# Mixture-of-experts feed-forward on one core: rows scattered into expert slots instead of gathered, all shared steps ahead of the routed ones

**Profile.** How to read it: one execution, slowest core, us unless ns; L and a number is a source line. 1 busy time by engine, 2 the same in 40 slices (tenths; PEclk the granted TensorE clock), 3 DMA queues, 4 the chain that set the end, 5 groups by cost and what they waited for, 6 DMA issues and landing times.

```text
span 194.0 us, 3163 instructions
## 1 busy us (share of the span) xinstructions
PE 124.9 (64%) x798; PEld 112.0 (58%) x799; DVE 137.3 (71%) x381; ACT 100.8 (52%) x268; POOL 135.5 (70%) x154
## 2 busy tenths in 40 slices
PE   0044502245579129239999989998997888999700
PEld 0032200024559028139899989997996777889600
DVE  3579999999947989996988664564544433554495
ACT  3046566358589919608444565564644444565200
POOL 3246999399939998985587787777778777864200
PEclk9999999999999999957999999999999999999995
DMA  5990276699997000000031433233223333200396
GB/s 174 381 386 8 34 99 84 202 337 404 394 394 290 0 0 0 0 2 0 27 84 48 114 97 90 75 88 99 93 79 87 72 75 90 66 0 5 99 301 249
DMA packets 13468, 24.88 MB, mean 128 GB/s; under 512 B 2603, under 2 KB 7214, under 8 KB 13456
## 3 DMA queue, kind: packets, MB, share of 16 engines
q1 hardware_dynamic: 9392, 17.52, 25.3%
q0 software_dynamic: 4064, 7.22, 15.8%
HBM read 20.53 MB, written 6.16 MB: 138 GB/s over the span
## 4 chain that ended last, share of the span: by engine, by line
DVE 35%; PE 35%; issue 10%; DMA 9%; ACT 4%; POOL 4%; SPq 1%; DVEq 0%; POOLq 0%; ACTq 0%
PE bank L1044 16%; PE bank L945 4%; PE bank L1053 4%; DMA y_pairs<-mx_buf,mc_buf 4%; DMA r<-context_dram 3%; POOL r L428 3%; DVE r L667 3%; DVE x L856 2%; DVE mc_buf L675 2%; DMA lo_raw<-y_pairs 2%; PE bank L1065 2%; DVE r L625 2%; PE bank L1070 2%; PE bank L1069 2%; PE bank L1066 2%
## 5 line engine op out<-in xcount | busy, mean ns | idle before, releaser
L1044 PE MATMUL bank<-w_hi,xT_hi 128*128 (+1 forms) x94 | 35.7, 379 | 9.9 <-DVE xT_lo L693 9.9
L277 POOL TENSOR_TENSOR w_lo<-lo_raw,w_hi 128x352 fp32r<-128x352 f32 (+1 forms) x29 | 35.7, 1244 | 7.0 <-ACT stack_hi L466 6.2
L435 POOL DMA_INDIRECT y_pairs<-mx_buf,mc_buf x31 | 31.2, 1008 | 12.3 <-issue 8.8
L693 DVE TENSOR_TENSOR xT_lo<-bank,xT_hi 128x256 fp32r<-128x256 f32 x45 | 18.8, 421 | 28.8 <-ACT xT_hi L530 28.4
L428 POOL DMA_INDIRECT r<-t_rows,smalli x31 | 31.4, 1013 | 10.5 <-issue 6.6
L1044 PE MATMUL bank<-w_lo,xT_hi 128*128 (+1 forms) x94 | 31.7, 337 | 0.0
L1044 PE MATMUL bank<-w_hi,xT_lo 128*128 (+1 forms) x94 | 31.6, 336 | 0.0
L570 ACT ACTIVATE r<-bank 128x176 f32<-128x176 f32 x47 | 14.9, 318 | 25.7 <-PE bank L1044 25.7
L1044 PEld LDWEIGHTS bank<-w_hi,xT_hi 128*128 128x128 f32 x94 | 18.9, 201 | 12.4 <-DVE xT_lo L693 7.6
L872 DVE TENSOR_TENSOR r<-r,bank 128x176 f32<-128x176 f32 x47 | 15.6, 333 | 13.2 <-ACT r L570 12.4
L945 PE MATMUL bank<-ident,r 128*128 128x128 f32 x90 | 19.8, 308 | 7.3 <-ACT r L536 4.7
(11 more groups left out here) (135 smaller groups left out, 314.5 us busy)
## 6 DMA issues: line engine op xcount, KB each, us to landing
lo_raw<-weights_dram SPq DMA_DIRECT2D x18, 480.0 KB, 7.0
hi_raw<-weights_dram SPq DMA_DIRECT2D x18, 128.0 KB, 7.2
lo_raw<-y_pairs SPq DMA_DIRECT2D x8, 256.0 KB, 4.4
x<-x_dram SPq DMA_DIRECT2D x4, 256.0 KB, 4.7
r<-context_dram SPq DMA_DIRECT2D x1, 1024.0 KB, 6.1
x<-mask_dram POOLq DMA_DIRECT2D x4, 256.0 KB, 5.6
t_rows<-r SPq DMA_DIRECT2D x4, 256.0 KB, 9.9
out_dram<-x SPq DMA_DIRECT2D x3, 256.0 KB, 3.3
```

What stands on the lines that cost most here:

```text
L277: last = eng.tensor_tensor(w_lo[:, lo], lo_raw[:, lo], w_hi[:, hi].bitcast(F32), ALU.subtract)
L435: pool.indirect_dma_start(y_dram, bass.IndirectOffsetOnAxis(ap=dest_of[:, j:j + 1], axis=0), yo[:, j % YSLOT, :], None, bounds_check=TOPK ...
L693: v.tensor_tensor(xT_lo[:, uk % 2, :], xT_ps[uk % 2][:, 0:D], xT_hi[:, uk % 2, :].bitcast(F32), ALU.subtract).then_inc(xT_split, 1)
L1044: last = mm(up_ps[(sk + 1) % 2][:, 0:UP], a[:, x, c * P:(c + 1) * P], wt[:, bass.ds(e * row + c * UP, UP)], start=(q == 0), stop=(q == 3 * ...
```

**Old kernel.**

| what | before |
| --- | --- |
| median of 3 runs | 197.44 us (197.14 to 199.58) |
| profiled execution, span | 194.0 us |
| busy: TensorE / VectorE / ScalarE / GpSimd | 124.9 / 137.3 / 100.8 / 135.5 us |
| instructions | 3163 |
| chain that ended last, by engine | VectorE 35%, TensorE 35%, issue 10%, DMA 9% |
| gathers L428 | 31 on GpSimd, 31.4 us busy, mean 1013 ns |
| scatters L435 | 31 on GpSimd, 31.2 us busy, mean 1008 ns |
| hardware DMA queue q1 | 9392 packets, 17.52 MB, 25.3% of 16 engines' span |
| software DMA queue q0 | 4064 packets, 7.22 MB, 15.8% of 16 engines' span |

**Computes.**

```python
x = x + _L0_xattn_ref(_layernorm(x), ctx_2048, mask)      # fp8 quantise both, batched 256x256x256 matmul, + mask
def _L0_ffn_ref(x, gate_w, w1, w2, w3, sw1, sw2, sw3):
    t = x.reshape(-1, 256)
    scores = softmax(t @ gate_w.T)
    weights, indices = top_k(scores, 2)
    y = 0
    for e in range(16):                                     # INTER = 176
        w_e = sum(where(indices == e, weights, 0.0), axis=-1)
        y = y + (silu(t @ w1[e].T) * (t @ w3[e].T)) @ w2[e].T * w_e[:, None]
    z = (silu(t @ sw1.T) * (t @ sw3.T)) @ sw2.T             # shared, inner width 352 = 2 x 176
    return (y + z).reshape(x.shape)
x = x + _L0_ffn_ref(_layernorm(x), ...)
```

**Patch.**

- The 31 routed tiles become 16 first tiles, one per expert in order (with expert numbers fixed when the program is built), and 15 overflow tiles whose expert is read at run time. All 16 shared steps come before them. The loop is gone; every step is unrolled.
- The one-hot tables, their matmul and the 31 gathers are gone. Each normalised row gets a 257th element, the number of its (token, choice) pair. GpSimd places the rows by 16 indirect DMAs (8 token tiles, 2 choices) into `x_slots`, a DRAM buffer of 31 x 128 rows. SyncE then loads one tile after the other with a plain DMA into 4 buffers, and VectorE copies the 257th column out as the destination for the scatter of the result.
- As unused slots must hold zeros and a destination out of bounds, `x_slots` is first overwritten (31 x 128 rows of 1028 bytes, 4.08 MB) from a blank row in SBUF. This DMA stands in the SyncE queue behind the gate and ahead of the weights. The wait for the mask ahead of the fifth expert's weights is gone.
- The splits of the weights are dealt out anew: VectorE takes ten low splits in steps 8 to 17, GpSimd fourteen before the placements and eight after them, ScalarE makes the high parts by one or two per step over more steps.
- The results are stored with the two choices of a token side by side, so that four loads instead of eight bring them back.

```diff
-PRE = 6
-N0 = PRE * NSH
-N1 = N0 + MAXT
+ROW = D + 1
+N0 = NT * NSH
+NSPILL = MAXT - E
+SPILL0 = N0 + E
-XSLOT = 8
+XSLOT = 4
+LO_STEP0, LO_STEPS = 8, tuple(range(18, 28))
+LO_BEFORE = tuple(k for k in range(18) if k not in LO_GATING)
+LO_AFTER = tuple(range(28, 2 * NW))
+LO_IDLE = 4
+HI_AT = {**{s: 2 for s in range(-2, 2)}, **{s: 1 for s in (2, 3, *range(10, 20))}}
...
 (SyncE)
             sp.dma_start(gate[:, :], gate_in).then_inc(gate_loaded, 16)
+            sp.wait_ge(blank_made, 1)
+            sp.dma_start(slot_rows, blank.unsqueeze(1).broadcast_to([P, MAXT, ROW])).then_inc(blanked, 16)
             for e in range(NW):
-                if e == EARLY:
-                    for b in range(B):
-                        sp.wait_ge(mask_added[b], 16)
+                if e == NW - 1:
+                    sp.wait_ge(blanked, 16)
                 sp.dma_start(lo_raw[:, e * WMAIN:(e + 1) * WMAIN], w_in[e, :, 0:WMAIN]) \
                     .then_inc(w_loaded[e], 16)
...
-                sp.dma_start(t_rows[b], r1[:, 2 * b:2 * b + 2, :].rearrange("p h d -> p (h d)")) \
-                    .then_inc(t_stored[b], 16)
+            for k in range(TOPK):
+                for g in range(2):
+                    sp.wait_ge(x_placed[k][g], 16 * (NT // 2))
+            for j in range(MAXT):
+                if j >= XSLOT:
+                    sp.wait_ge(xT_in_psum, turned(N0 + j - XSLOT) + 1)
+                    sp.wait_ge(dest_made, j - XSLOT + 1)
+                sp.dma_start(xg[j % XSLOT], slot_rows[:, j, :]).then_inc(slot_loaded[j % XSLOT], 16)
...
 (GpSimd)
-            for j in range(XSLOT // 2, MAXT + SCATTER_LAG):
-                if j < MAXT:
-                    gather(j)
-                if 0 <= j - SCATTER_LAG < MAXT:
-                    scatter(j - SCATTER_LAG)
+            for k in LO_BEFORE[LO_FIRST:]:
+                split_lo(nc.gpsimd, k)
+            pool.wait_ge(t_made, NT)
+            pool.wait_ge(blanked, 16)
+            pool.wait_ge(slots_made, 1)
+            for i in range(NT):
+                place(i, 0)
+            for g in range(2):
...
+                link(nc.gpsimd.tensor_tensor(r1[:, tiles, D], r1[:, tiles, D], ones_t[:, tiles], ALU.add))
+                for i in range(g * (NT // 2), (g + 1) * (NT // 2)):
+                    place(i, 1)
+            for k in LO_AFTER[:LO_IDLE]:
+                split_lo(nc.gpsimd, k)
+            for j in range(MAXT):
+                scatter(j)
+                if j < len(LO_AFTER) - LO_IDLE:
+                    split_lo(nc.gpsimd, LO_AFTER[LO_IDLE + j])
...
 (VectorE)
-            extra = {-1: [top_two], 1: [first_slots], 2: [pair_slots, tile_one_hots],
-                     3: [place_one_hots], 5: [slot_tables], 6: [tile_experts]}
+            extra = {-1: [top_two], 0: [spill_tiles, pair_slots], 2: [tile_experts]}
...
 (TensorE)
-            def weights_of(sk):
-                if not routed(sk):
-                    return (sk if sk < N0 else sk - N1) % NSH
-                return slot_of[sk]
+            def weights_of(n):
+                if not routed(n):
+                    return n % NSH
+                return slot_of[n] if n >= SPILL0 else NSH + n - N0
```

More of the change, by code:

```diff
@@ L112, in build, with table @@
         mterm = mx_buf[:, :].rearrange("p (k n) -> p k n", k=2)
-        xg = [r2[:, k * D:(k + 1) * D] for k in range(4)] + [r1[:, i, :] for i in (NT - 2, NT - 1, 0, 1)]
-        sil = r2[:, 1024:1024 + 2 * INTER].rearrange("p (k f) -> p k f", k=2)
+        xg = [r2[:, k * ROW:(k + 1) * ROW] for k in range(XSLOT)]
+        sil = r2[:, 1040:1040 + 2 * INTER].rearrange("p (k f) -> p k f", k=2)
         hbuf = r2[:, 1408:1408 + 2 * D].rearrange("p (k f) -> p k f", k=2)
         yo = mx_buf[:, :].rearrange("p (k d) -> p k d", k=YSLOT)
-        y_buf = lo_raw[:, NSH * WMAIN:NSH * WMAIN + TOPK * NT * D].rearrange("p (k b d) -> p k b d", k=TOPK, b=B)
+        y_buf = lo_raw[:, NSH * WMAIN:NSH * WMAIN + TOPK * NT * D].rearrange("p (b h k d) -> p b h k d", b=B, h=2, k=TOPK)
+        blank = lo_raw[:, NW * WMAIN - ROW:NW * WMAIN]
         qf = q_ctx[:, :, :].rearrange("p a d -> p (a d)").bitcast(F32)
[L123 to L128, removed]
+        def table(lo, k):
+            return qf[:, lo:lo + k * NT * E]
+        probs = table(0, 1).rearrange("p (i e) -> p i e", e=E)
+        ta, tb = [table(128 * k, 1).rearrange("p (i e) -> p i e", e=E) for k in (1, 2)]
+        pair_t = table(128, 2).rearrange("p (i k e) -> p i k e", k=TOPK, e=E)
+        before_t = table(128, 2).rearrange("p (a b) -> p a b", b=E)
+        picked = table(384, 2).rearrange("p (i k e) -> p i k e", k=TOPK, e=E)
+        placed = table(640, 1).rearrange("p (i e) -> p i e", e=E)
+        spilled = table(768, 1).rearrange("p (i e) -> p i e", e=E)
+        more = table(896, 1)[:, 0:E * (NT - 1)].rearrange("p (e m) -> p e m", m=NT - 1)
         mv = small[:, 0:2 * NT].rearrange("p (i s) -> p i s", s=2)
@@ L187, in build @@
         x_scaled, x_quant, att_done = sem("x_scaled"), sem("x_quant"), sem("att_done")
-        t_made, t_stored = sem("t_made"), [sem(f"t_stored{b}") for b in range(B)]
+        t_made = sem("t_made")
+        blank_made, blanked = sem("blank_made"), sem("blanked")
         w_hi_made, w_lo_made, w_lo_made_v = sem("w_hi_made"), sem("w_lo_made"), sem("w_lo_made_v")
@@ L192, in build @@
         chosen_made, prefix_done = sem("chosen_made"), sem("prefix_done")
-        onehot_made, table_done, table_made, experts_made = (
-            sem("onehot_made"), sem("table_done"), sem("table_made"), sem("experts_made"))
+        slots_made, experts_made = sem("slots_made"), sem("experts_made")
+        x_placed = [[sem(f"x_placed{k}_{g}") for g in range(2)] for k in range(TOPK)]
         xT_in_psum, xT_hi_made, xT_split = sem("xT_in_psum"), sem("xT_hi_made"), sem("xT_split")
@@ L198, in build @@
         y_done, y_copied, z_added = sem("y_done"), sem("y_copied"), sem("z_added")
-        x_gathered = [sem(f"x_gathered{k}") for k in range(XSLOT)]
+        slot_loaded = [sem(f"slot_loaded{k}") for k in range(XSLOT)]
+        dest_made = sem("dest_made")
         y_scattered = [sem(f"y_scattered{k}") for k in range(YSLOT)]
-        y_loaded = [[sem(f"y_loaded{k}_{b}") for b in range(B)] for k in range(TOPK)]
+        y_loaded = [sem(f"y_loaded{b}") for b in range(B)]
         mixed, out_stored = sem("mixed"), sem("out_stored")
@@ L222, in index @@
         def index(n):
-            if routed(n):
-                return n - N0 + PRE
-            return n // NSH if n < N0 else PRE + MAXT + (n - N1) // NSH
+            return n - N0 + NT if routed(n) else order(n)
         def opens(n):
-            return routed(n) or n % NSH == (0 if n < N0 else N1 % NSH)
+            return routed(n) or n % NSH == 0
         def turned(n):
@@ L240, in closes @@
         def closes(n):
-            return routed(n) or n + 1 >= NTILE or index(n + 1) != index(n)
+            return routed(n) or n % NSH == NSH - 1
         def last_user(i):
@@ L266, in stack_cols, with wait_lo @@
             return slice(k // 2 * WROW + WMAIN, (k // 2 + 1) * WROW)
-        def lo_before(k):
-            return sum(m not in LO_ON_DVE for m in range(k))
+        def wait_lo(eng, k):
+            if k in LO_ON_DVE:
+                eng.wait_ge(w_lo_made_v, LO_ON_DVE.index(k) + 1)
+            else:
+                eng.wait_ge(w_lo_made, LO_ON_POOL.index(k) + 1)
         def split_lo(eng, k):
@@ L284, in split_lo @@
             last.then_inc(w_lo_made_v if k in LO_ON_DVE else w_lo_made, 1)
[L289 to L317, removed]
         @block.sync
@@ L346, in _ @@
             for b in range(B):
-                for k in range(TOPK):
-                    sp.dma_start(y_buf[:, k, b, :], y_rows[k, b]).then_inc(y_loaded[k][b], 16)
+                sp.dma_start(y_buf[:, b, :, :, :].rearrange("p h k d -> p (h k d)"), y_rows[b]).then_inc(y_loaded[b], 16)
             for b in range(B - 1):
@@ L415, in _ @@
+            nc.gpsimd.iota(iota_v, pattern=[[1, NSPILL]], base=0, channel_multiplier=0,
                            allow_small_or_imprecise_dtypes=True)
-            link(nc.gpsimd.memset(before, 0.0))
[L418 to L430, removed]
+            nc.gpsimd.iota(thr, pattern=[[P, NT - 1]], base=P, channel_multiplier=0, allow_small_or_imprecise_dtypes=True)
@@ new lines, in _ @@
+            nc.gpsimd.iota(first_slot, pattern=[[P, E]], base=0, channel_multiplier=0,
+                           allow_small_or_imprecise_dtypes=True)
+            nc.gpsimd.iota(spill_shift, pattern=[[-P, E]], base=P * (E - 1), channel_multiplier=0,
+                           allow_small_or_imprecise_dtypes=True)
+            nc.gpsimd.iota(r1[:, :, D], pattern=[[TOPK * S, B], [TOPK, 2]], base=0, channel_multiplier=2 * TOPK,
+                           allow_small_or_imprecise_dtypes=True)
@@ new lines, in _, with place @@
+            nc.gpsimd.memset(ones_t, 1.0)
+            link(nc.gpsimd.memset(before, 0.0))
```

(146 more changed lines are left out.)

199 lines of the change are left out of this document (78 added, 121 removed).

**Effect.** Slower: a run takes 1.6% more time than it did.

The changed kernel takes 201.80 us (median of 4 runs, 200.61 to 202.99) against 197.41 us before; the ratio is 1.0165, 95% interval 1.0105 to 1.0226. It is slower, by 1.7%; as the interval has 2% inside it, whether the loss is over 2% is not settled.

A forecast was written before the change was run, and what follows sets the result against it. The prediction took three stages to bound the kernel: a prologue on VectorE, the routing chain behind the gate, and the steps on TensorE. It summed 197.4 - 3 + 8 to about 202 us, range 193 to 209.

The forecast's parts named there:

- The rival: Follow-up runs on blanks and first weights: blanks hold back other loads whatever the order; logits after 70 us, 198 us or more.
- a gain of 3 us in the steps and the routing: Steps on TensorE and routing chain: 8.4 us returned, 7.8 us back, perhaps 1 us at the end, 1 to 2 us routing.
- a loss of about 8 us in the prologue: Prologue on VectorE: blanks queued ahead of the first weights delay the context's scaling; VectorE loses 7 to 10 us.
- That the blanks delay the first weights, and through ScalarE's order the context and VectorE: Prologue: weights land near 23 instead of 10.8 us, ScalarE's scaling starts near 25, VectorE waits behind it.
- Its size, 7 to 10 us: Prologue: VectorE's loss from the late context, with blanks taking 11.4 us or more at 357 GB/s.
- That nothing later returns the loss: After the prologue: VectorE, in order and nearly always busy, loses 7 to 10 us that no later stage returns.
- That the routing chain gains only 1 to 2 us, with slot numbers at about the same place: Routing chain behind the gate: slot numbers stay at about 79.3 us; dropping the one-hots and what followed gains 1 to 2 us.
- That the routed tiles lose their 8.4 us of waiting for GpSimd's gathers: Steps on TensorE: 31 routed tiles started over 68.4 us where 30 intervals need 60; without gathers about 8.4 us is returned.
- That the four shared steps give most of this back when they move to the front: Steps: four shared steps formerly beside the last scatters now precede the routed tiles at about 1.95 us each, costing 7.8 us.
- The other outcome, about 191 us if only the gains stay: Prologue: first weights don't queue behind the blanks, or slack absorbs them; about 191 us. Faster by over 2% had chance 0.16.

**Why the total came out as forecast while two of its terms were off.**

**The main cause.** The kernel became slower, from 197.4 to 201.8 us, because 4.08 MB of blanks stand in the SyncE queue ahead of the first expert's weights, while ScalarE and GpSimd, which work in program order, wait for these weights before they come to the context. The scaling of the context started at 29.82 us instead of 13.88, VectorE stood still for 12.4 us, and the gate's logits came 13.9 us later. Moving only the early splits of these weights behind the scaling, with the same transfers in the same order, took the kernel from 201.8 to 189.7 us (ratio to before 0.952, interval 0.943 to 0.961); issuing the first expert's weights ahead of the blanks took it to 191.4 us (0.964, 0.956 to 0.972). The blanks added alone to the kernel before made it 12.1 us slower in one run (210.7 against 198.6 us). The rival, that the traffic itself costs whatever the order, is out but for 1.2 to 2.7 us, by which the logits still came later in the two runs without the wait.

The queue's part in this is told by the rows: the gate's 16 KB, issued behind x and the context, took 7.1 us to land, and the first weights, issued behind the blanks, landed after them. From 10.9 to 23.2 us the queue moved no packet of over 2 KB, so none of the weights' main rows (3840 bytes each), although their issue had begun at 5.07 us. The Trainium skill, page "DMA: Bandwidth & Descriptors", section "Queues, rings and completion order", states that each DMA engine consumes the descriptors of a queue in ring order; the trace agrees.

**The forecast, point by point.** It was 202 us, range 193 to 209, as the sum of 197.4, a gain of 3 us in the steps and the routing, and a loss of about 8 us in the prologue; 201.8 us were measured. It gave a loss of over 2% a chance of 0.55 and a change within 2% one of 0.29; the measured loss of 1.7%, interval 1.05 to 2.26%, does not decide between the two.

- *That the blanks delay the first weights, and through ScalarE's order the context and VectorE:* right, and shown by three runs. *Its size, 7 to 10 us:* too small; 13.9 us. The mis-sized term is the transfer: the forecast took 4.08 MB at 357 GB/s, the queue's bytes over its busy time, 11.4 us or more, weights near 23 and scaling near 25 us. From the landing of the gate (10.9 us) to that of the blanks (26.8 us) it took 15.9 us; as long as packets of under 2 KB went alone (to 23.2 us), 3.30 MB moved at 268 GB/s. The gate itself landed 1.6 us later than before, and the weights landed near 28.4. VectorE took up the scaled context at 30.89 us instead of 17.58.
- *That nothing later returns the loss:* right for the prologue's own work. In the kernel before with the blanks alone, 14.35 us at the logits cost 12.1 us in the end, in one run.
- *That the routing chain gains only 1 to 2 us, with slot numbers at about the same place:* wrong. From logits to slot numbers it took 14.1 us instead of 21.0. The step that failed is the pricing of VectorE's operations at their durations of before, which held GpSimd's weight splits beside them: an addition of 128x128 took 1.44 us then and 0.29 us now, a cast of 128x16 (the slot numbers to integers) took 1.50 and now 0.17. The change lets GpSimd finish its early splits and wait idle for the slot numbers. With eight 128x608 operations put on GpSimd in that gap, the same arithmetic took 19.0 us, and the addition 1.44 us again.
- *That the routed tiles lose their 8.4 us of waiting for GpSimd's gathers:* nearly right. They started over 61.75 us instead of 68.42, 6.7 us less; the first tiles still lost time to VectorE's splits (118.34, 120.78, 123.67, then 2.0 us apart).
- *That the four shared steps give most of this back when they move to the front:* right. The last step started at 180.09 instead of 179.57 us, but it now is a routed one: the copy of the last result came 4.8 us after it, at 184.88, instead of 1.6 us ahead of it, at 178.00.
- *Sum:* the forecast's -3 and +8 were in the traces -6.6 and +13.9, which leave 7.3 us there (2.9 us more than between the medians). Each term was about half of what was measured, with opposite signs, so most of their errors cancelled. That the total came so near is luck, and no proof of the terms.
- *The other outcome, about 191 us if only the gains stay:* it does not follow from the forecast's own terms, as 197.4 less 3 is 194.4. With the wait taken out the kernel took 189.7 and 191.4 us, so the gains were larger than priced, and 191 was hit by chance.

VectorE's slower operations fit what the Trainium skill, page "SBUF — State Buffer", section "Who interferes with whom", says: a VectorE instruction with two SBUF inputs contends with a GpSimd instruction that reads SBUF, a reduction does not. In the run with the eight wide operations on GpSimd most two-input ones took 0.87 to 1.64 us and the reductions 0.27 to 0.42, as without them; but a comparison with two SBUF inputs (128x256) stayed at 0.42 us and a 128x16 operation at 0.16, so not every such instruction was held up. The cast, which has one input, was held up as well (0.87 us instead of 0.17).

What stays open: why the blanks moved at a lower rate. The reads of the weights did not set it, as none of their main rows had moved yet where 268 GB/s were measured; whether the packets of 1028 bytes did, or that this is a store to DRAM, was not tried. The context, issued ahead of the blanks, was taken up by VectorE at 9.42 us instead of 7.84 (10.37 and 10.24 us in the two runs without the wait), and the reason is not shown. Whether ScalarE's wait or GpSimd's would have been enough by itself was not tried either, as the splits of both were moved together. That the last 6.4 us come from the order of the steps is read from the traces, and no run put the shared steps back to the end.

**What to carry to other kernels.**

A transfer that nobody needs soon can delay whatever stands behind it in its queue, and then whatever the waiting engine has behind that wait in its program, as 4.08 MB of blanks did here: follow the queue first, then each engine's order, and issue it behind what the first waits need, or move the wait. When the duration of an operation is taken from a trace, look at what ran beside it; here VectorE's durations held GpSimd's presence, and a change that quieted GpSimd made them shorter without touching the operations. When a sum of two terms comes out right, check each against its own milestones before trusting either.

**What the runs showed of the hardware that was not expected.**

- The issue of the first weights behind the 4.08 MB transfer held the SyncE queue for 12.33 us (0.88 us in the kernel before), and for 12.2 to 13.1 us on the transfer behind the blanks in each of the other runs that had the blanks.
- One store of 3968 rows of 1028 bytes took 21.3 to 22.6 us from issue to landing in all six kernels that had it, also where the first weights were issued ahead of it (21.6 us). In the changed kernel packets of under 2 KB, moving alone from 10.9 to 23.2 us, made 268 GB/s; in the kernel before, the queue moved 368 GB/s from 3.3 to 11.0 us.
- Eight GpSimd operations of 1.48 us each made most of VectorE's two-input operations beside them two to five times as long; 22 small ones of 0.48 us made them 1.4 to 2.6 times as long.
